# Rotary attention's scores: six rounded products from high and low parts in place of two fp32 products

## The chip, the cores and the metric

The kernel runs on one core of one Trainium2 chip. A core has a matrix engine (PE, with its weight loads shown as PEld), a vector engine (DVE), a scalar engine (ACT), GpSimd (POOL) and SyncE (SP), each with its own queue of instructions, which it takes in order. They wait for one another by semaphores only. The metric is device time in microseconds; lower is better.

## The reference

One layer stack on x of shape (16, 256, 128), fp32: causal attention with a position bias, an expert-choice feed-forward part, rotary attention, and the feed-forward part again, each added to x. The change touches the rotary attention alone:

```python
q, k, v = split_heads(q), split_heads(k), split_heads(v)   # 16 heads of 64, 256 tokens, 16 batches
q, k = (_rope(q), _rope(k))                                # turns the first 32 of the 64 dimensions
sim = jnp.einsum('bhid,bhjd->bhij', q, k) * SCALE
attn = jax.nn.softmax(sim, axis=-1)
out = jnp.einsum('bhij,bhjd->bhid', attn, v)
```

## The kernel before, in words

`build` runs four parts one after the other: `causal_attention` (names with a_), `expert_choice_ffn` (f_), `rotary_attention` (b_), and the feed-forward part again. The rotary part works on one batch at a time and in it on four groups (g = 0 to 3) of four heads, so it has 64 groups in all. Each engine runs its own Python function `iteration` for a batch: batch 0 written out, fourteen batches in a hardware loop of two, the last batch and one pass more written out.

The first 32 dimensions of the four heads of a group fill the 128 partitions (32 each), and so do the last 32. The first are turned (`rot`), the last are not (`flat`). In both, columns 0 to 255 are queries and 256 to 511 keys (W = 512).

The work is a software pipeline over groups. In the pass of group g:

- PE does `scores` of g, `attend_v` of g-2, the projections of g+2 (`project_rot`, `project_v`, `project_flat`), `transpose_p` of g-1 for its four heads, and in one group of each batch more: `transpose_x` of the next batch at g = 1 (X_AT), `project_out` of the batch before at g = 2 (Y_AT).
- `scores` (lines 1422 to 1433) multiplies in fp32: for each half t of the 128 query rows, for `rot` and then `flat`, for the four heads. Head i uses rows 32i to 32i+31 of the array and its own PSUM bank S[i]. It waits until `rot` and `flat` of g are there and until all exponentials of g-1 are done (they read the same banks).
- DVE does `greatest` (line 1617, four of them), then `copy_o`, `inverse` of the first two heads, `rotate` of g+2 (lines 1610 and 1611), and the copies of transposed probabilities of heads 0 and 3 of g-1 (line 1629). At g = 0 it also does the statistics and `prep_n` of the next batch (line 67).
- ACT does `exps` of heads 0, 1, 2 (line 1551), then `copy_v` (line 1538) and `copy_flat` (line 1544) of g+2, then `exps` of head 3, then the copies of heads 1 and 2 of g-1 (line 1558).
- POOL does `normalise` of heads 0 and 1 (line 1354), at g = 0 the small `prep_r` of the next batch (lines 60 and 62), then `turn` of g+2 (lines 1345 and 1348), then `normalise` of heads 2 and 3.

Before the first pass, POOL turns groups 0 and 1, and ACT makes `copy_flat` of groups 0 and 1 and `copy_v` twice.

Of the kernel before, what the change touches and what calls it, by code (L numbers as in the profile page):

```python
# [7 lines left out]
F32 = mybir.dt.float32  # L8
F32R = mybir.dt.float32r
# [7 lines left out]
N = 256  # L17
# [16 lines left out]
def need(eng, sem, value):  # L34

    if isinstance(value, int) and value <= 0:
        return
    eng.wait_ge(sem, value)
# [1205 lines left out]
def rotary_attention(nc, ctx, x, ident, wqk, wv, wout, bout, cos, sin):  # L1244
# [9 lines left out]
    def sb(name, shape, dt=F32):  # L1254
        return ctx.enter_context(nc.sbuf_tensor("b_" + name, shape, dt))

    def bank(name):
# [14 lines left out]
    swapped = [sb(f"swapped{u}", [128, W]) for u in range(2)]  # L1272
    scaled = [sb(f"scaled{u}", [128, W]) for u in range(2)]
    turned = sb("turned", [128, W])
    rot, flat = sb("rot", [128, GROUPS, W]), sb("flat", [128, GROUPS, W])
    v = [sb(f"v{u}", [128, NH, H * DH]) for u in range(2)]
    prob = [sb(f"prob{n}", [128, NH, N]) for n in range(8)]
    prob_t = [sb(f"prob_t{n}", [128, NH, N]) for n in range(8)]
# [2 lines left out]
    S = [bank(f"S{i}") for i in range(GH)]  # L1281
    K = [bank(f"K{i}") for i in range(4)]

    names = ("w0_loaded w1_loaded w2_loaded c_loaded pre hi split ready prep mv veps rstd xn xb xt xth xtl rp rv tu rot fp flat vp vs "
             "sc mx ex rc scaled tr pta ptv ot o y xadd")
    s = ctx.enter_context(semaphores(nc, "b_", names))
    LOOPS = (NB - 2) // 2
# [37 lines left out]
    @blk.gpsimd  # L1325
    def _(pool):
        nc.gpsimd.memset(consts[:, 0:1], EPS)
        nc.gpsimd.memset(consts[:, 1:2], -0.5).then_inc(s["ready"], 1)
        pool.wait_ge(s["ready"], 1)

        def prep_r(b):
            pool.wait_ge(s["mv"], b + 1)
            rstd_tiles(nc, pool, mv, consts, rstd, s["veps"], b + 1).then_inc(s["rstd"], 1)

        def prep_x(b):
            pool.wait_ge(s["xn"], b + 1)
            nc.gpsimd.tensor_tensor(x[:, bass.ds(2 * b, 2), :], x[:, bass.ds(2 * b, 2), :],
                                    b_all[:, :].rearrange("p (a d) -> p a d", a=1).broadcast_to([128, NH, D]),
                                    ALU.add).then_inc(s["xb"], 1)

        def turn(b, g):
            unit = GROUPS * b + g
            pool.wait_ge(s["rv"], unit + 1)
            need(pool, s["rot"], unit)
            nc.gpsimd.tensor_tensor(turned[:, :], swapped[g % 2][:, :], turn_s[:, :], ALU.mult).then_inc(s["tu"], 1)  # L1345
            pool.wait_ge(s["tu"], unit + 1)
            need(pool, s["sc"], unit - 3)
            nc.gpsimd.tensor_tensor(rot[:, g, :], scaled[g % 2][:, :], turned[:, :], ALU.add).then_inc(s["rot"], 1)  # L1348

        def normalise(b, g, i):  # L1350
            n, at = H * b + GH * g + i, GH * (g % 2) + i
            pool.wait_ge(s["rc"], PAIRS * b + (GH * g + i) // 2 + 1)
            r = r_sum[:, at, :].rearrange("p (t a) -> p t a", a=1).broadcast_to([128, NH, N])
            nc.gpsimd.tensor_tensor(prob[at][:, :, :], prob[at][:, :, :], r, ALU.mult).then_inc(s["scaled"], 1)  # L1354

        prep_r(0)
        pool.wait_ge(s["c_loaded"], 64)
        prep_x(0)
        for g in range(LEAD):
            turn(0, g)  # L1360

        def iteration(b, par, attend, prep):
            for g in range(GROUPS):
                if attend:
                    normalise(b, g, 0)
                    normalise(b, g, 1)
                if prep and g == 0:
                    prep_r(b + 1)
                if (u := group(b, par, g, LEAD, attend, prep)) is not None:
                    turn(u[0], u[2])  # L1370
                if attend:
                    normalise(b, g, 2)
                    normalise(b, g, 3)
                if prep and g == 1:
                    prep_x(b + 1)
        stepper(pool, iteration)

    @blk.tensor
    def _(pe):
# [41 lines left out]

        def scores(b, g):
            unit = GROUPS * b + g
            pe.wait_ge(s["rot"], unit + 1)
            pe.wait_ge(s["flat"], unit + 1)
            need(pe, s["ex"], GH * unit)
            for t in range(NH):
                for part, of in enumerate((rot, flat)):
                    for i in range(GH):
                        rows = slice(RD * i, RD * i + RD)  # L1430
                        last = nc.tensor.matmul(S[i][:, N * t:N * t + N], of[rows, g, 128 * t:128 * t + 128], of[rows, g, N:W],  # L1431
                                                start=(part == 0), stop=(part == 1))
            last.then_inc(s["sc"], 1)

        def transpose_p(b, g, i):
# [79 lines left out]
    @blk.scalar  # L1515
    def _(act):
        def split_w(part):
            cols = W_PARTS[part]
            act.wait_ge(s[f"w{part}_loaded"], 16)
            if part < 2:  # L1520
                queries = w_in[:, cols].rearrange("p (g k c) -> p g k c", k=2, c=128)[:, :, 0, :]
                nc.scalar.mul(queries, queries, SCALE).then_inc(s["pre"], 1)
                act.wait_ge(s["pre"], part + 1)
            nc.scalar.copy(w_hi[:, cols], w_in[:, cols]).then_inc(s["hi"], 1)

        split_w(0)

        def prep_t(b):
            act.wait_ge(s["xt"], b + 1)
            need(act, s["vp"], GROUPS * b)  # L1530
            need(act, s["rp"], GROUPS * b)
            need(act, s["fp"], GROUPS * b)
            nc.scalar.copy(xt_hi[:, :], K[0][:, 0:N]).then_inc(s["xth"], 1)

        def copy_v(b, par, c, bank_):
            act.wait_ge(s["vp"], GROUPS * b + c + 1)
            need(act, s["ot"], GROUPS * (b - 1))
            nc.scalar.copy(v[par][:, c // 2, 512 * (c % 2):512 * (c % 2) + 512], bank_[:, :]).then_inc(s["vs"], 1)

        def copy_flat(b, g, bank_):  # L1540
            unit = GROUPS * b + g
            act.wait_ge(s["fp"], unit + 1)
            need(act, s["sc"], unit - 3)
            nc.scalar.copy(flat[:, g, :], bank_[:, :]).then_inc(s["flat"], 1)

        def exps(b, g, i):
            n, at = H * b + GH * g + i, GH * (g % 2) + i
            act.wait_ge(s["mx"], n + 1)
            need(act, s["tr"], n - 7)
            for t in range(NH):  # L1550
                last = nc.scalar.activation(prob[at][:, t, :], S[i][:, N * t:N * t + N], ACT.Exp,  # L1551
                                            bias=shift[:, at, t:t + 1], accum_out=total[:, at, t:t + 1])
            last.then_inc(s["ex"], 1)

        def copy_p(b, g, i):
            act.wait_ge(s["tr"], H * b + GH * g + i + 1)
            need(act, s["ot"], GROUPS * b + g - 1)
            nc.scalar.copy(prob_t[GH * (g % 2) + i][:, :, :],
                           K[i][:, :].rearrange("p (k q) -> p k q", k=NH)).then_inc(s["pta"], 1)

        prep_t(0)
        split_w(1)
        split_w(2)
        copy_flat(0, 0, K[2])
        copy_flat(0, 1, S[2])
        copy_v(0, 0, 0, K[1])
        copy_v(0, 0, 1, S[1])

        def iteration(b, par, attend, prep):
            for g in range(GROUPS):  # L1570
                u = group(b, par, g, LEAD, attend, prep)
                if attend:
                    exps(b, g, 0)
                    exps(b, g, 1)
                    exps(b, g, 2)
                if u is not None:
                    copy_v(u[0], u[1], u[2], K[1])
                    copy_flat(u[0], u[2], K[2])
                if attend:
                    exps(b, g, 3)  # L1580
                if (n := group(b, par, g, -1, attend, prep)) is not None:
                    copy_p(n[0], n[2], 1)
                    copy_p(n[0], n[2], 2)
                if g == X_AT and prep:
                    prep_t(b + 1)
        stepper(act, iteration)

    @blk.vector
    def _(dve):
# [16 lines left out]
        def rotate(b, g, bank_):  # L1606
            unit = GROUPS * b + g
            dve.wait_ge(s["rp"], unit + 1)
            need(dve, s["rot"], unit - 1)
            nc.vector.tensor_tensor(scaled[g % 2][:, :], bank_[:, :], turn_c[:, :], ALU.mult)  # L1610
            nc.vector.stream_shuffle(swapped[g % 2][:, :], bank_[:, :], [i ^ 1 for i in range(32)]).then_inc(s["rv"], 1)  # L1611

        def greatest(b, g, i):
            n, at = H * b + GH * g + i, GH * (g % 2) + i
# [35 lines left out]
        rotate(0, 0, K[3])  # L1650
        split_w(2)
        rotate(0, 1, S[3])

        def iteration(b, par, attend, prep):
            for g in range(GROUPS):
# [15 lines left out]
                    inverse(b, g, 1)  # L1671
                if n is not None:
                    copy_p(n[0], n[2], 3)
                if prep and g == 0:
                    prep_n(b + 1)
                if g == X_AT and prep:
# [110 lines left out]
```

## Time and profile before

| | value |
|---|---|
| median of 3 runs | 1333.5 us (1331.98 to 1337.03) |
| the profiled execution's own time | 1333.17 us |
| its span, first to last instruction | 1331.3 us |
| granted PE clock, mean over the span | 0.973 |
| busy: PE / PEld | 1226.0 us (92%) / 981.8 us (74%) |
| busy: DVE / ACT / POOL | 928.8 (70%) / 773.8 (58%) / 769.5 us (58%) |
| rotary part, about | 515 to 1112 us of the span |

Busy time is time in which at least one instruction of the engine was running, so a PE that is busy nearly all the time may still be held up inside. An fp32 product of the program shows as two matmul records and two weight loads; a product of operands of type fp32r (rounded fp32) shows as one of each. PEclk, the granted clock, is 1.00 at the higher of the two levels (2.4 GHz) and 0.50 at the lower (1.2 GHz).

### The profile page before, as it was taken

What the parts mean: (1) busy time and instruction counts of PE and PEld (TensorE: products, weight loads), DVE (VectorE), ACT (ScalarE), POOL (GpSimd) and SP (SyncE); (2) the same over time, 40 slices, a digit from 0 to 9 for tenths busy, and PEclk for the clock granted to TensorE, in tenths of its full rate; (3) what the DMA queues carried; (4) which work ended last, traced back from release to release, by engine and by line L of the source; (5) the groups of instructions that cost most, each with busy time, mean ns of one, the idle gap of its engine ahead of it and who ended that gap; (6) DMA issues with size and microseconds to landing.
All of it is one profiled execution on the core that took longest, in us unless ns stands there. A gap on an engine that the chain in (4) does not pass through costs nothing. (4 is left out here: it accounts for less than half of the span.)

```text
span 1331.3 us, 37497 instructions
## 1 busy us (share of the span) xinstructions
PE 1226.0 (92%) x12970; PEld 981.8 (74%) x12970; DVE 928.8 (70%) x2979; ACT 773.8 (58%) x2157; POOL 769.5 (58%) x875
## 2 busy tenths in 40 slices
PE   5999999996989997899999999999999996989996
PEld 3666666665857886787877787888887874866886
DVE  3888888885574466777777777777777764575456
ACT  3888888884554312666676666666666663545320
POOL 4566665554463302777877777777877874444210
PEclk9999999997989998999999999999999998989998
DMA  8000000000002202000000000000000000001302
GB/s 152 2 1 0 0 0 0 0 1 18 2 24 80 83 6 84 1 1 2 1 0 0 0 0 0 0 0 0 0 0 0 0 1 17 2 25 56 90 22 66
DMA packets 32643, 24.63 MB, mean 18 GB/s; under 512 B 4107, under 2 KB 31148, under 8 KB 32556
## 3 DMA queue, kind: packets, MB, share of 16 engines
q1 hardware_dynamic: 30220, 21.95, 6.2%
q10 hardware_dynamic: 2336, 1.57, 0.7%
q8 instruction: 48, 0.79, 0.2%
q14 instruction: 39, 0.32, 0.1%
HBM read 21.02 MB, written 2.49 MB: 18 GB/s over the span
## 5 line engine op out<-in xcount | busy, mean ns | idle before, releaser
L1551 ACT ACTIVATE b_prob<-b_S,b_shift 128x256 f32<-128x256 f32 x512 | 236.8, 482 | 196.9 <-DVE b_shift L1617 196.9
L1354 POOL TENSOR_TENSOR b_prob<-b_prob,b_r_sum 128x512 f32<-128x512 f32 x256 | 260.7, 1039 | 126.7 <-DVE b_r_sum L1624 126.3
L1617 DVE TENSOR_REDUCE b_shift<-b_S 128x2 f32<-128x512 f32 x256 | 158.8, 682 | 62.7 <-PE b_S L1431 62.6
L235 POOL TENSOR_TENSOR a_prob<-a_prob,a_shift 128x256 f32<-128x256 f32 (+1 forms) x128 | 103.2, 827 | 115.4 <-DVE a_shift L507 115.4
L1440 PE MATMUL b_K<-identity,b_prob 128*128 128x128 f32 x1024 | 134.4, 277 | 6.5 <-DVE b_o_t L1636 3.4
L1440 PEld LDWEIGHTS b_K<-identity,b_prob 128*128 128x128 f32 x1024 | 111.5, 141 | 21.7 <-issue 12.4
L1455 PE MATMUL b_K<-b_prob_t,b_v 128*64 128x256 f32 x1024 | 124.7, 385 | 1.7 <-DVE b_prob_t L1629 1.7
L313 PE MATMUL a_K<-identity,a_prob 128*128 128x128 f32 x768 | 117.9, 280 | 7.9 <-DVE a_o L525 7.9
L1551 ACT ACTIVATION_READ_ACCUMULATOR b_prob<-b_S,b_shift 128x1 f32 x512 | 108.8, 213 | 0.0
L507 DVE CUSTOM_DVE_ANT_0 a_prob<-a_S,a_bias 128x256 f32<-128x256 f32 x256 | 107.5, 420 | 0.0
L1455 PEld LDWEIGHTS b_K<-b_prob_t,b_v 128*64 128x64 f32 x1024 | 68.3, 136 | 50.1 <-issue 20.5
L313 PEld LDWEIGHTS a_K<-identity,a_prob 128*128 128x128 f32 x768 | 84.6, 141 | 23.7 <-DVE a_o L525 14.7
L1629 DVE COPY b_prob_t<-b_K 128x512 f32<-128x512 f32 x128 | 87.9, 687 | 16.6 <-PE b_K L1440 10.7
L1014 POOL TENSOR_TENSOR f_w_w_lo<-f_w_w_in,f_w_w_hi 128x512 fp32r<-128x512 f32 x32 | 41.0, 1286 | 93.0 <-ACT f_w_w_hi L1010 93.0
L1165 DVE TENSOR_TENSOR f_e_hid<-f_e_act_g,f_e_U 128x512 f32<-128x512 f32 x64 | 44.0, 688 | 70.4 <-ACT f_e_act_g L1142 70.4
L1142 ACT ACTIVATE f_e_act_g<-f_e_G 128x512 f32<-128x512 f32 x64 | 38.3, 598 | 90.4 <-PE f_e_U L1195 90.4
L439 ACT COPY a_prob_t<-a_K 128x384 f32<-128x384 f32 x192 | 85.3, 480 | 9.0 <-PE a_K L313 8.8
L504 DVE CUSTOM_DVE_ANT_0 a_prob<-a_S,a_bias 128x128 f32<-128x128 f32 x256 | 72.6, 284 | 25.5 <-issue 25.5
L1431 PE MATMUL b_S<-b_rot 32*128 32x256 f32 x1024 | 85.8, 404 | 4.0 <-ACT b_prob L1551 3.4
L1348 POOL TENSOR_TENSOR b_rot<-b_scaled,b_turned 128x512 f32<-128x512 f32 x64 | 81.6, 1276 | 8.4 <-POOL b_turned L1345 6.7
L1345 POOL TENSOR_TENSOR b_turned<-b_swapped,b_turn_s 128x512 f32<-128x512 f32 x64 | 82.4, 1288 | 0.8 <-DVE b_swapped L1611 0.7
L1405 PE MATMUL b_K<-b_xt_hi,b_w_hi 128*128 128x256 f32 x252 | 78.2, 310 | 2.6 <-DVE b_xt_lo L1604 2.6
(225 smaller groups left out, 3230.5 us busy)
## 6 DMA issues: line engine op xcount, KB each, us to landing
f_w_w_in<-wg SPq DMA_DIRECT2D x32, 128.0 KB, 2.2
f_w_w_in<-wu SPq DMA_DIRECT2D x32, 128.0 KB, 2.3
f_w_w_down<-wd SPq DMA_DIRECT2D x32, 128.0 KB, 2.2
out<-tokens SPq DMA_DIRECT2D x1, 2048.0 KB, 8.7
a_bias<-a_bias_by_distance SPq DMA_DIRECT2D x16, 64.0 KB, 4.2
a_bias<-a_bias_by_distance ACTq DMA_DIRECT2D x16, 64.0 KB, 7.4
b_w_in<-b_wqk SPq DMA_DIRECT2D x1, 768.0 KB, 5.1
b_w_in<-b_wv SPq DMA_DIRECT2D x1, 512.0 KB
```

The source lines that it names most:

```text
L235: last = nc.gpsimd.tensor_tensor(two, two, shift[:, GH * (g % 2):GH * (g % 2) + 2, t:t + 1].broadcast_to([128, 2, cols.stop - cols.start]) ...
L313: last = nc.tensor.transpose(K[i][:, 128 * c:128 * c + 128], prob[g % 2][:, i, 128 * c:128 * c + 128], ident[:, :])
L439: nc.scalar.copy(prob_t[g % 2][i // 2][:, i % 2, :], K[i][:, 0:CAUSAL]).then_inc(s["pta"], 1)
L507: nc.vector.tensor_tensor_reduce(out=prob[g % 2][:, i, 128:CAUSAL], in0=S[i][:, 128:CAUSAL], in1=bias[:, g, i, :], scale=-SCALE, scalar=BI ...
L1345: nc.gpsimd.tensor_tensor(turned[:, :], swapped[g % 2][:, :], turn_s[:, :], ALU.mult).then_inc(s["tu"], 1)
L1354: nc.gpsimd.tensor_tensor(prob[at][:, :, :], prob[at][:, :, :], r, ALU.mult).then_inc(s["scaled"], 1)
L1431: last = nc.tensor.matmul(S[i][:, N * t:N * t + N], of[rows, g, 128 * t:128 * t + 128], of[rows, g, N:W], start=(part == 0), stop=(part == 1))
L1440: last = nc.tensor.transpose(K[i][:, N * kt + 128 * t:N * kt + 128 * t + 128], prob[at][:, t, 128 * kt:128 * kt + 128], ident[:, :])
L1455: last = nc.tensor.matmul(K[0][DH * e:DH * e + DH, N * p:N * p + N], v[par][:, kt, DH * h:DH * h + DH], prob_t[GH * (g % 2) + i][:, kt, :] ...
L1551: last = nc.scalar.activation(prob[at][:, t, :], S[i][:, N * t:N * t + N], ACT.Exp, bias=shift[:, at, t:t + 1], accum_out=total[:, at, t:t ...
L1617: nc.vector.tensor_reduce(shift[:, at, :], S[i][:, :].rearrange("p (t k) -> p t k", t=NH), AX.X, ALU.max, negate=True).then_inc(s["mx"], 1)
L1629: nc.vector.tensor_copy(prob_t[GH * (g % 2) + i][:, :, :], K[i][:, :].rearrange("p (k q) -> p k q", k=NH)).then_inc(s["ptv"], 1)
```

## The change

Each operand of the scores is kept as a high part, rounded to fp32r, and a low part, which is the value minus its high part, also as fp32r. The sum high x high + low x high + high x low takes the place of the fp32 product. For a group this makes 2 halves x 6 terms x 4 heads = 48 products in place of 16. Four new steps make the parts: `high_flat` and `high_rot` on ACT, `low_rot` on POOL, `low_flat` on DVE, each over 128x512. `rot` and `flat` become two buffers in place of four slots; the parts have two buffers each.

```diff
-    rot, flat = sb("rot", [128, GROUPS, W]), sb("flat", [128, GROUPS, W])
+    rot, flat = [sb(f"rot{u}", [128, W]) for u in range(2)], [sb(f"flat{u}", [128, W]) for u in range(2)]
+    rot_hi, rot_lo = ([sb(f"rot_{n}{u}", [128, W], F32R) for u in range(2)] for n in ("hi", "lo"))
+    flat_hi, flat_lo = ([sb(f"flat_{n}{u}", [128, W], F32R) for u in range(2)] for n in ("hi", "lo"))
...
 POOL:
+        def low_rot(b, g):
+            unit = GROUPS * b + g
+            pool.wait_ge(s["rot_h"], unit + 1)
+            need(pool, s["sc"], unit - 1)
+            nc.gpsimd.tensor_tensor(rot_lo[g % 2][:, :], rot[g % 2][:, :], rot_hi[g % 2][:, :].bitcast(F32),
+                                    ALU.subtract).then_inc(s["rot_l"], 1)
...
-        for g in range(LEAD):
-            turn(0, g)
+        turn(0, 0)
+        low_rot(0, 0)
+        turn(0, 1)
...
+                if (u := group(b, par, g, 1, attend, prep)) is not None:
+                    low_rot(u[0], u[2])
                 if (u := group(b, par, g, LEAD, attend, prep)) is not None:
                     turn(u[0], u[2])
...
 PE, scores:
-            pe.wait_ge(s["rot"], unit + 1)
-            pe.wait_ge(s["flat"], unit + 1)
+            pe.wait_ge(s["rot_l"], unit + 1)
+            pe.wait_ge(s["flat_l"], unit + 1)
             need(pe, s["ex"], GH * unit)
+            hi, lo = (rot_hi[g % 2], flat_hi[g % 2]), (rot_lo[g % 2], flat_lo[g % 2])
+            terms = [(hi[part], hi[part]) for part in range(2)] + [(lo[part], hi[part]) for part in range(2)] + \
+                    [(hi[part], lo[part]) for part in range(2)]
             for t in range(NH):
-                for part, of in enumerate((rot, flat)):
+                for n, (queries, keys) in enumerate(terms):
                     for i in range(GH):
                         rows = slice(RD * i, RD * i + RD)
-                        last = nc.tensor.matmul(S[i][:, N * t:N * t + N], of[rows, g, 128 * t:128 * t + 128], of[rows, g, N:W],
-                                                start=(part == 0), stop=(part == 1))
+                        last = nc.tensor.matmul(S[i][:, N * t:N * t + N], queries[rows, 128 * t:128 * t + 128], keys[rows, N:W],
+                                                start=(n == 0), stop=(n + 1 == len(terms)))
...
 ACT:
+        def high_flat(b, g):
+            unit = GROUPS * b + g
+            act.wait_ge(s["flat"], unit + 1)
+            need(act, s["sc"], unit - 1)
+            nc.scalar.copy(flat_hi[g % 2][:, :], flat[g % 2][:, :]).then_inc(s["flat_h"], 1)
+
+        def high_rot(b, g):
+            unit = GROUPS * b + g
+            act.wait_ge(s["rot"], unit + 1)
+            need(act, s["sc"], unit - 1)
+            nc.scalar.copy(rot_hi[g % 2][:, :], rot[g % 2][:, :]).then_inc(s["rot_h"], 1)
...
         copy_v(0, 0, 1, S[1])
+        high_flat(0, 0)
+        high_rot(0, 0)
...
                 if attend:
                     exps(b, g, 3)
+                if (u := group(b, par, g, 1, attend, prep)) is not None:
+                    high_flat(u[0], u[2])
+                    high_rot(u[0], u[2])
...
 DVE:
+        def low_flat(b, g):
+            unit = GROUPS * b + g
+            dve.wait_ge(s["flat_h"], unit + 1)
+            need(dve, s["sc"], unit - 1)
+            nc.vector.tensor_tensor(flat_lo[g % 2][:, :], flat[g % 2][:, :], flat_hi[g % 2][:, :].bitcast(F32),
+                                    ALU.subtract).then_inc(s["flat_l"], 1)
...
                 if n is not None:
                     copy_p(n[0], n[2], 3)
+                if (u := group(b, par, g, 1, attend, prep)) is not None:
+                    low_flat(u[0], u[2])
```

ACT, the end of one pass and the start of the next, before (`b_prob3` is head 3 of the group, `b_prob_t5` and `b_prob_t6` the transposed probabilities of heads 1 and 2 of the group ahead of it):

```order
L1551 ACTIVATE b_prob2,b_total<-b_S2,b_shift 128x256 x2
L1538 COPY b_v1<-b_K1 128x512
L1544 COPY b_flat<-b_K2 128x512
L1551 ACTIVATE b_prob3,b_total<-b_S3,b_shift 128x256 x2
L1558 COPY b_prob_t5<-b_K1 128x512
L1558 COPY b_prob_t6<-b_K2 128x512
L1551 ACTIVATE b_prob4,b_total<-b_S0,b_shift 128x256 x2
```

and now, at the same place (`b_flat0` is written for g+2, `b_flat_hi1` and `b_rot_hi1` are the high parts of g+1):

```order
L1578 ACTIVATE b_prob2,b_total<-b_S2,b_shift 128x256 x2
L1553 COPY b_v1<-b_K1 128x512
L1559 COPY b_flat0<-b_K2 128x512
L1578 ACTIVATE b_prob3,b_total<-b_S3,b_shift 128x256 x2
L1565 CAST b_flat_hi1<-b_flat1 128x512
L1571 CAST b_rot_hi1<-b_rot1 128x512
L1585 COPY b_prob_t5<-b_K1 128x512
L1585 COPY b_prob_t6<-b_K2 128x512
```

The two casts for the next group stand behind head 3's exponentials and ahead of the two copies.

POOL, one pass of batch 0, before:

```order
L1354 TENSOR_TENSOR b_prob0<-b_prob0,b_r_sum 128x512
L1354 TENSOR_TENSOR b_prob1<-b_prob1,b_r_sum 128x512
L1345 TENSOR_TENSOR b_turned<-b_swapped0,b_turn_s 128x512
L1348 TENSOR_TENSOR b_rot<-b_scaled0,b_turned 128x512
L1354 TENSOR_TENSOR b_prob2<-b_prob2,b_r_sum 128x512
L1354 TENSOR_TENSOR b_prob3<-b_prob3,b_r_sum 128x512
```

and now:

```order
L1363 TENSOR_TENSOR b_prob0<-b_prob0,b_r_sum 128x512
L1363 TENSOR_TENSOR b_prob1<-b_prob1,b_r_sum 128x512
L1356 TENSOR_TENSOR b_rot_lo1<-b_rot1,b_rot_hi1 128x512
L1347 TENSOR_TENSOR b_turned<-b_swapped0,b_turn_s 128x512
L1350 TENSOR_TENSOR b_rot0<-b_scaled0,b_turned 128x512
L1363 TENSOR_TENSOR b_prob2<-b_prob2,b_r_sum 128x512
L1363 TENSOR_TENSOR b_prob3<-b_prob3,b_r_sum 128x512
```

The subtraction for g+1 stands between the first two normalisations and the turn of g+2.

## Rows read from the trace of the kernel before

**Rows 1.** Busy time by stretch: us, then PE, PEld, DVE, ACT, POOL, clock, DMA

```profile
660.00:1100.00 440.00, 437.38 (x4266) 354.28 (x4267) 318.22 (x679) 280.70 (x976) 333.54 (x324) 1.00 0.00 0
```

**Rows 2.** PE in order of time: start, length, engine, line, out<-in; five passes

```profile
700.75 0.71 PE L1431 MATMUL b_S<-b_rot 32*128 32x256 f32 x8
...
708.77 0.71 PE L1431 MATMUL b_S<-b_rot 32*128 32x256 f32 x8
...
709.74 0.61 PE L1431 MATMUL b_S<-b_rot 32*128 32x256 f32 x8
710.17 0.61 PE L1431 MATMUL b_S<-b_flat 32*128 32x256 f32 x8
710.71 1.95 PE L1455 MATMUL b_K<-b_prob_t,b_v 128*64 128x256 f32 x16
...
714.80 2.14 PE L1440 MATMUL b_K<-identity,b_prob 128*128 128x128 f32 x16
716.87 0.71 PE L1431 MATMUL b_S<-b_rot 32*128 32x256 f32 x8
...
725.32 0.71 PE L1431 MATMUL b_S<-b_rot 32*128 32x256 f32 x8
...
736.90 0.71 PE L1431 MATMUL b_S<-b_rot 32*128 32x256 f32 x8
```

**Rows 3.** The other engines in the pass that starts at 708.77

```profile
710.95 2.48 DVE L1617 TENSOR_REDUCE b_shift<-b_S 128x2 f32<-128x512 f32 x4 [1.37 <-PE b_S L1431]
711.75 0.47 ACT L1551 ACTIVATE b_prob<-b_S,b_shift 128x256 f32<-128x256 f32 x1 [2.24 <-DVE b_shift L1617]
...
715.08 0.58 ACT L1544 COPY b_flat<-b_K 128x512 f32<-128x512 f32 x1
...
716.47 1.08 ACT L1558 COPY b_prob_t<-b_K 128x512 f32<-128x512 f32 x2
...
716.98 0.69 DVE L1629 COPY b_prob_t<-b_K 128x512 f32<-128x512 f32 x1 [0.17 <-PE b_K L1440]
```

**Rows 4.** Groups of like instructions: line, operation, count, busy us, mean ns

```profile
L1010 ACT CAST f_w_w_hi<-f_w_w_in 128x512 fp32r<-128x512 f32 x32 | 19.5, 611 | 12.8 <-DMA f_w_w_in<-wu 12.8
L1014 POOL TENSOR_TENSOR f_w_w_lo<-f_w_w_in,f_w_w_hi 128x512 fp32r<-128x512 f32 x32 | 41.0, 1286 | 93.0 <-ACT f_w_w_hi L1010 93.0
L1165 DVE TENSOR_TENSOR f_e_hid<-f_e_act_g,f_e_U 128x512 f32<-128x512 f32 x64 | 44.0, 688 | 70.4 <-ACT f_e_act_g L1142 70.4
```

**Rows 5.** Line 1239 alone in a stretch; and two fp32r products in a row

```profile
490.00:495.00 5.00, 5.00 (x190) 5.00 (x188) 1.00 0.01 3
...
714.44 0.28 PE L1405 MATMUL b_K<-b_xt_hi,b_w_hi 128*128 128x256 f32 x1
714.56 0.28 PE L1406 MATMUL b_K<-b_xt_lo,b_w_hi 128*128 128x256 f32 x1
```

**Rows 6.** DVE and POOL side by side, before the first pass

```profile
526.53 1.21 DVE L1644 TENSOR_TENSOR b_w_lo<-b_w_in,b_w_hi 128x1024 fp32r<-128x1024 f32 x1
526.72 2.17 POOL L1345 TENSOR_TENSOR b_turned<-b_swapped,b_turn_s 128x512 f32<-128x512 f32 x1 [0.66 <-DVE b_swapped L1611]
```

**Rows 7.** PE after idle time, in brackets; and three stretches with their clock

```profile
482.63 17.64 PE L1239 MATMUL f_c_Y<-f_eo_all,f_c_mix 32*128 32x128 f32 x562 [2.42 <-DVE f_c_mix L1222]
539.01 1.24 PE L1431 MATMUL b_S<-b_rot 32*128 32x256 f32 x8 [3.38 <-ACT b_prob L1551]
542.35 0.39 PE L1405 MATMUL b_K<-b_xt_hi,b_w_hi 128*128 128x256 f32 x1
1102.15 1.97 PE L1440 MATMUL b_K<-identity,b_prob 128*128 128x128 f32 x16 [1.33 <-DVE b_o_t L1636]
...
484.00:485.00 1.00, 1.00 (x28) 1.00 (x24) 1.00 (x4) 0.00 (x0) 0.00 (x0) 0.50 0.00 0
540.00:541.00 1.00, 1.00 (x16) 0.90 (x12) 1.00 (x2) 0.00 (x0) 0.94 (x1) 0.50 0.00 0
1103.00:1104.00 1.00, 1.00 (x11) 0.88 (x9) 0.71 (x2) 1.00 (x5) 1.00 (x2) 1.00 0.00 0
```

More of the change, by code:

```diff
@@ L1282, in rotary_attention @@
     K = [bank(f"K{i}") for i in range(4)]
-    names = ("w0_loaded w1_loaded w2_loaded c_loaded pre hi split ready prep mv veps rstd xn xb xt xth xtl rp rv tu rot fp flat vp vs "
+    names = ("w0_loaded w1_loaded w2_loaded c_loaded pre hi split ready prep mv veps rstd xn xb xt xth xtl rp rv tu rot rot_h rot_l fp flat flat_h flat_l vp vs "
              "sc mx ex rc scaled tr pta ptv ot o y xadd")
@@ L1346, in turn @@
             pool.wait_ge(s["tu"], unit + 1)
-            need(pool, s["sc"], unit - 3)
-            nc.gpsimd.tensor_tensor(rot[:, g, :], scaled[g % 2][:, :], turned[:, :], ALU.add).then_inc(s["rot"], 1)
+            need(pool, s["rot_l"], unit - 1)
+            nc.gpsimd.tensor_tensor(rot[g % 2][:, :], scaled[g % 2][:, :], turned[:, :], ALU.add).then_inc(s["rot"], 1)
+        def low_rot(b, g):
[4 more added lines that the diff above has]
+                                    ALU.subtract).then_inc(s["rot_l"], 1)
         def normalise(b, g, i):
@@ L1542, in copy_flat @@
             act.wait_ge(s["fp"], unit + 1)
-            need(act, s["sc"], unit - 3)
-            nc.scalar.copy(flat[:, g, :], bank_[:, :]).then_inc(s["flat"], 1)
+            need(act, s["flat_l"], unit - 1)
+            nc.scalar.copy(flat[g % 2][:, :], bank_[:, :]).then_inc(s["flat"], 1)
+        def high_flat(b, g):
[8 more added lines that the diff above has]
+            nc.scalar.copy(rot_hi[g % 2][:, :], rot[g % 2][:, :]).then_inc(s["rot_h"], 1)
         def exps(b, g, i):
@@ L1652, in _ @@
         rotate(0, 1, S[3])
+        low_flat(0, 0)
         def iteration(b, par, attend, prep):
```

## The prediction

> **What bounds the kernel now.** I read the busy times by stretch first: in 440 us of the rotary part PE is busy for 437.4, at clock 1.00, the other engines for 281 to 334 [rows 1]. The reader is to see a matrix engine that never rests. Then PE in order of time: the score blocks of five groups start at 700.75, 708.77, 716.87, 725.32 and 736.90 [rows 2], so the passes of g = 3, 0, 1, 2 last 8.02, 8.10, 8.45 and 11.58 us, 36.15 a batch; the last is long by the output projection of the batch before. Inside a pass: scores 1.94 us (708.77 to 710.71), transposes from 6.03 to 8.10 us after the start, and the next scores at once.
>
> But scores also wait for the last exponential. Against 708.77, the others stand so [rows 3]: reductions from 2.18, first exponential at 2.98, `copy_flat` at 6.31, and the next ACT work behind head 3's exponentials, the copies of line 1558, at 7.70. So the chain scores, maximum, exponentials ends at about 7.7, PE's own work at 8.1. Two limits 0.4 us apart, and new work at the end of the chain will show.
>
> **The score block, now 48 products.** Before, a round of four heads (one term, one half) steps by 0.43 us (709.74 to 710.17 [rows 2]); four rounds are 1.72, the other 0.22 is the start and the drain. An fp32r product of 256 columns steps by 0.12 us over the whole array (714.44 to 714.56 [rows 5]). From below, if four row groups still run side by side as well as line 1239, another product with 32 rows a head: 190 records in 5.00 us, 26.3 ns each [rows 5], so 48 x 26.3 ns = 1.26, with 0.22 about 1.5. From above, if the row groups of fp32r products take turns: 48 x 0.12 + 0.22 = 6.0. I take 1.54, since line 1239 is the nearest row by shape (it has half the columns, but as fp32). PE gains 0.40 a group.
>
> The trace shows that line 1239 keeps up a weight load and a product of 128 columns every 26 ns, 105 ns for a row group [rows 5]. The Trainium skill, TensorE: Matmul & The Clock Gate, The mechanism, says that a weight load overlaps running matmuls only when its row group differs; with LDWEIGHTS (loading the stationary operand) at 107 ns for 128 columns each round would be load plus product, and my estimate from the page is 12 x 0.23 + 0.22 = 3.0 us in place of 1.54. By that rule line 1239 could not do what the row shows, so the trace disagrees, and I leave the sum as it is.
>
> **The high parts, on ACT.** A cast of 128x512 from SBUF takes 611 ns [rows 4]; two copies in a row take 1.08 [rows 3], so the second starts 0.5 behind the first. From 7.70: both done at 7.70 + 0.54 + 0.61 = 8.85. They stand behind head 3's exponentials, on the chain. Behind them wait the two copies of line 1558, which `attend_v` needs only after the next scores: free.
>
> **The low part of rot, on POOL.** 1.29 us, by the same operation at line 1014 [rows 4]. It waits for `high_rot`, so 8.93 to 10.21 with 0.08 for the signal. Queued behind it on POOL are the turn of g+2 and two normalisations (2 x 1.29 + 2.04 = 4.6 us), done about 4 us into the next pass, where PE's transposes want them at 6: free. POOL's whole queue of a pass, 8.0 us (four normalisations 4.1, turn 2.6, the new 1.3), still fits into one of 10.6.
>
> **The low part of flat, on DVE.** 0.69 us (line 1165 [rows 4]). DVE gets to it after the copy that starts at 8.21 and ends at 8.90 [rows 3]; its input is there by 8.3. So it wants to start at 8.90, POOL's at 8.93. Both read two SBUF tensors. In the rows before the first pass such a pair meets: the DVE subtraction runs 526.53 to 527.74, and the POOL product that starts at 526.72 takes 2.17 us [rows 6] where this shape takes 1.29 [rows 4], 0.88 longer for an overlap of 1.02. So it is held until DVE is done. Priced at 0.69 a group: the later of the two ends at 10.90 whichever goes first. Bounds: 0, if they miss each other, and 0.69 + 1.29 = about 2.0, if DVE loses to the subtraction and again to the turn behind it.
>
> What hangs on the rule: the Trainium skill, SBUF — State Buffer, Who interferes with whom, has it that a DVE instruction with two SBUF inputs contends with a GpSimd instruction that reads SBUF, and that the loser fully blocks. With it a group costs 0.69 more than without; rows 6 side with it.
>
> **The sum per pass.** The next scores start at about 10.90 + 0.10 - 0.40 (shorter scores move the chain) = 10.6. PE's own work ends at 7.6 to 8.05, so PE idles for 2.55 to 3.0. Increments: g = 3: 10.6 - 8.02 = 2.58; g = 0: 2.50; g = 1: 2.15; at g = 2 PE's work lasts 11.58 - 0.40 = 11.18 and covers the chain: -0.40. A batch: +6.83. Fifteen batches: 102. The last has g = 0 and 1 alike (+4.65) and no next groups to prepare at g = 2 and 3 (-0.8): +3.9. Ahead of the first pass the two casts and the subtraction are exposed once: +2.5. Together +109.
>
> **The clock.** In this trace PE's clock was lost after gaps of 2.42 us (0.50 at 484) and 3.38 us (0.50 at 540), and kept at 1.00 after 1.33 us [rows 7]. The new gaps, 47 of them, lie between the two that lost it. What it costs: after the 3.38 gap the score block took 542.35 - 539.01 = 3.34 us, 1.40 more than 1.94 [rows 2, 7], and scores are on the chain. Bounds: none of the 47, and all, 66 us. I take half, 33, as a gap of 2.42 is hardly enough by the rows and the losses need not follow each gap.
>
> Total: the span 1331.3 + 109 + 33 = 1473; around it the profiled execution has 1.9 more (1333.17), so 1475. The median of the runs, 1333.5, is 0.3 above the profiled execution: nothing to add.
>
> **Rivals.**
> 1. The chain without the meeting of DVE and POOL and without loss of clock: 109 - 47 x 0.69 = 77, so 1410. For it: 0.03 us decide who meets whom, and shorter gaps (1.9 to 2.3) lie under 2.42. Against: both end near 8.9 in every pass.
> 2. DVE loses twice, gaps become 4 us, and the clock goes each time: 109 + 47 x 1.3 + 66 = 236, so 1569. For it: the turn is queued right behind the subtraction on POOL. Against: DVE is ready first by the rows.
> 3. fp32r row groups take turns: 6.0 us in place of 1.54, and then g = 2 grows too. 64 x 4.46 = 285 on top of 109, with no gain from PE anywhere: about 1730 with the clock kept for the most part. For it: no row here shows fp32r products in row groups. Against: line 1239 runs its row groups side by side with the same number and shape of weights.
> 4. Faster: the parts never end last. If ACT made them in its idle time before the exponentials (it waits 2.24 us for DVE at 711.75 [rows 3]), PE alone would set the pass and 64 x 0.40 = 26 us would go: 1308. It decides at the point where the low parts are ready by 7.7 us. Against: ACT takes its queue in order, and the casts are written behind head 3's exponentials.
>
> **How the numbers follow.** Forecast (exposed chain with meeting, half the clock): chance 0.58, 1475, its own range 1435 to 1515. Rival 1: 0.14. Rival 2: 0.13. Rival 3 or something between it and the forecast: 0.09. Rival 4: 0.04. The rest, 0.02, is no change. The range goes from just under rival 1 up to just short of rival 2, 1403 to 1560, and leaves out rivals 3 and 4 and part of 2. A difference of 0.5%, 7 us, is about what a measurement of this kernel can tell from no change. Slower 0.94, same 0.02, faster 0.04.
>
> **What would show it.** Score blocks of about 1.5 us from start to `attend_v`; score starts 10.6 apart at g = 3, 0, 1 and 11.2 at g = 2; idle time of PE before the score line of 2.5 to 3 us, put down to the low part of rot on POOL or that of flat on DVE, some 130 us in all; ACT's first cast right behind head 3's exponentials; one of the two subtractions longer than 0.69 or 1.29 by the other; a granted clock at 0.5 in some of the passes. Score blocks of 3 us or more at clock 1.00 would make the first term wrong; gaps under 1 us, the chain; a clock of 1.00 throughout, the last term.

## The result and the profile after

The kernel after takes 1484.15 us (median of 4 runs, 1482.43 to 1493.88), the kernel before 1333.24 us in the same session: ratio 1.114, 95% interval 1.112 to 1.117. The forecast of 1475 and its range hold the time. The terms of the sum do not all hold: the chain and the clock came out smaller than forecast, and one cost was not in the sum at all.

The page of the kernel after, from its parts on costly groups (line, engine, operation, out<-in, count, then busy us, mean ns, idle time before them and what ended it) and on queues (packets, MB, share):

```profile
span 1483.8 us, 40067 instructions
PE 1245.4 (84%) x13994; PEld 1004.1 (68%) x13994; DVE 986.4 (66%) x3043; ACT 843.4 (57%) x2285; POOL 873.6 (59%) x939
L1446 PE MATMUL b_S<-b_rot_hi 32*128 32x256 f32 x512 | 47.6, 357 | 129.1 <-POOL b_rot_lo L1356 129.1
L1356 POOL TENSOR_TENSOR b_rot_lo<-b_rot,b_rot_hi 128x512 fp32r<-128x512 f32 x64 | 103.8, 1622 | 79.6 <-ACT b_rot_hi L1571 79.6
q8 instruction: 104, 1.70, 0.5%
```

PE now idles 129.1 us ahead of the scores, all of it put down to the low part of `rot` on POOL (some 130 us were forecast). The last line is the queue that brings instructions; before the change it was `q8 instruction: 48, 0.79, 0.2%`. The forecast has no term for it.

The stretch of [rows 1] again, and two stretches of 1 us (columns as there; the third last number is the clock):

```profile
660.00:1100.00 440.00, 357.43 (x3923) 292.65 (x3922) 290.77 (x585) 263.88 (x850) 326.12 (x296) 0.92 0.01 2
...
715.00:716.00 1.00, 1.00 (x32) 1.00 (x28) 0.00 (x0) 0.00 (x0) 0.92 (x2) 0.58 0.00 0
716.00:717.00 1.00, 1.00 (x18) 0.78 (x16) 0.06 (x1) 0.00 (x0) 1.00 (x2) 0.50 0.00 0
```

PE is busy for 357 of 440 us where it was for 437, and its clock is 0.92 where it was 1.00: after the gap that ends at 714.43 it falls to 0.50.

Next PE in order of time over two batches, the starts of the score blocks (compare [rows 2]), idle time before them in brackets:

```profile
704.14 0.39 PE L1446 MATMUL b_S<-b_rot_hi 32*128 32x256 f32 x4
...
714.43 0.39 PE L1446 MATMUL b_S<-b_rot_hi 32*128 32x256 f32 x4 [2.58 <-POOL b_rot_lo L1356]
...
726.29 0.39 PE L1446 MATMUL b_S<-b_rot_hi 32*128 32x256 f32 x4 [2.58 <-POOL b_rot_lo L1356]
...
736.60 0.39 PE L1446 MATMUL b_S<-b_rot_hi 32*128 32x256 f32 x4 [2.37 <-POOL b_rot_lo L1356]
...
747.87 0.39 PE L1446 MATMUL b_S<-b_rot_hi 32*128 32x256 f32 x4
...
758.54 0.39 PE L1446 MATMUL b_S<-b_rot_hi 32*128 32x256 f32 x4 [2.96 <-POOL b_rot_lo L1356]
...
759.35 0.30 PE L1446 MATMUL b_S<-b_rot_hi 32*128 32x256 f32 x4
759.47 0.38 PE L1446 MATMUL b_S<-b_flat_hi 32*128 32x256 f32 x4
761.30 0.59 PE L1446 MATMUL b_S<-b_rot_hi,b_rot_lo 32*128 32x256 f32 x4 [1.45 <-issue]
```

The passes that start at 704.14, 714.43, 726.29 and 736.60 last 10.29, 11.86, 10.31 and 11.27 us. The 11.86 is a 10.4 with a lost clock: the same pass of an earlier batch, with its clock kept, takes 10.44 (576.95 to 587.39). The next batch takes longer, and its score block at 758.54 has something new: after 32 of its 48 products PE stops for 1.45 us in the middle of the block, released by nothing that the profile shows ("issue"). This comes once in two batches, and PE's loop (`stepper`) goes round once in two batches: seven rounds, six jumps back to its start, six stops of 1.16 to 1.55 us. The view of waits has them in one line (us in total, times, longest):

```profile
PE b_S L1446 <- issue: 8.1, 6, 1.6
```

Last, the other engines where the chain ends, in the pass that starts at 704.14:

```profile
711.43 0.62 ACT L1565 CAST b_flat_hi<-b_flat 128x512 fp32r<-128x512 f32 x1
711.94 0.63 ACT L1571 CAST b_rot_hi<-b_rot 128x512 fp32r<-128x512 f32 x1
...
712.49 0.68 DVE L1649 TENSOR_TENSOR b_flat_lo<-b_flat,b_flat_hi 128x512 fp32r<-128x512 f32 x1
...
712.65 1.64 POOL L1356 TENSOR_TENSOR b_rot_lo<-b_rot,b_rot_hi 128x512 fp32r<-128x512 f32 x1 [1.47 <-ACT b_rot_hi L1571]
```

The casts run behind head 3's exponentials, then DVE starts its subtraction, then POOL; POOL's takes 1.64 where the same operation at line 1014 took 1.29 [rows 4], and PE starts 0.14 after it, at 714.43.

### The profile page after: what moved, and what is told of

Read it like the earlier page. It is cut to its first block and busy times, and to the rows that moved or that the text cites. A ratio compares the mean times of both kernels' runs of the same rounds, so it can differ in the third digit from the quotient of the medians.

```text
span 1483.8 us, 40067 instructions
## 1 busy us (share of the span) xinstructions
PE 1245.4 (84%) x13994; PEld 1004.1 (68%) x13994; DVE 986.4 (66%) x3043; ACT 843.4 (57%) x2285; POOL 873.6 (59%) x939
## 3 DMA queue, kind: packets, MB, share of 16 engines
q10 hardware_dynamic: 2336, 1.57, 0.7%
## 5 line engine op out<-in xcount | busy, mean ns | idle before, releaser
L1446 PE MATMUL b_S<-b_rot_hi 32*128 32x256 f32 x512 | 47.6, 357 | 129.1 <-POOL b_rot_lo L1356 129.1
L1356 POOL TENSOR_TENSOR b_rot_lo<-b_rot,b_rot_hi 128x512 fp32r<-128x512 f32 x64 | 103.8, 1622 | 79.6 <-ACT b_rot_hi L1571 79.6
L1470 PE MATMUL b_K<-b_prob_t,b_v 128*64 128x256 f32 x1024 | 147.4, 438 | 1.8 <-DVE b_prob_t L1668 1.8
L1455 PE MATMUL b_K<-identity,b_prob 128*128 128x128 f32 x1024 | 129.7, 276 | 4.4 <-DVE b_o_t L1675 3.4
L1446 PEld LDWEIGHTS b_S<-b_rot_hi 32*128 32x128 f32 x512 | 28.1, 204 | 142.5 <-issue 122.0
L1470 PEld LDWEIGHTS b_K<-b_prob_t,b_v 128*64 128x64 f32 x1024 | 77.7, 157 | 50.5 <-issue 21.5
```

What stands on the lines that cost most here:

```text
L1356: nc.gpsimd.tensor_tensor(rot_lo[g % 2][:, :], rot[g % 2][:, :], rot_hi[g % 2][:, :].bitcast(F32), ALU.subtract).then_inc(s["rot_l"], 1)
L1455: last = nc.tensor.transpose(K[i][:, N * kt + 128 * t:N * kt + 128 * t + 128], prob[at][:, t, 128 * kt:128 * kt + 128], ident[:, :])
L1470: last = nc.tensor.matmul(K[0][DH * e:DH * e + DH, N * p:N * p + N], v[par][:, kt, DH * h:DH * h + DH], prob_t[GH * (g % 2) + i][:, kt, :] ...
```

## The experiments

Theory after the two traces: 150.9 us are an exposed chain (casts, subtractions), the lost clock, and stops at the start of PE's loop. Rivals: the products themselves cost the time; the work on ACT, DVE and POOL costs it wherever it is written; the loop costs the same in both kernels. All were timed in three rounds (the control in five) beside the kernel before, whose median was 1332.9 to 1333.3.

| run | median us | ratio to before (95%) |
|---|---|---|
| parts_alone | 1492.26 | 1.120 (1.117 to 1.124) |
| six_alone | 1364.55 | 1.025 (1.022 to 1.028) |
| filled | 1472.10 | 1.106 (1.102 to 1.110) |
| unrolled_pe | 1450.64 | 1.090 (1.086 to 1.095) |
| filled_u | 1429.04 | 1.072 (1.069 to 1.074) |
| before_u | 1329.60 | 0.998 (0.997 to 1.000) |
| no_low_flat_u | 1420.19 | 1.065 (1.062 to 1.067) |
| no_low_rot_u | 1377.88 | 1.034 (1.030 to 1.037) |
| four_terms | 1443.20 | 1.082 (1.078 to 1.085) |
| early_all_u | 1387.73 | 1.041 (1.039 to 1.043) |
| early_queries_u | 1365.37 | 1.024 (1.022 to 1.027) |
| rounded_once | 1290.70 | 0.969 (0.966 to 0.971) |

### The products or the parts

**The parts made and waited for, the scores as before (parts_alone):**

```diff
-            terms = [(hi[part], hi[part]) for part in range(2)] + ...
+            terms = [(rot[g % 2], rot[g % 2]), (flat[g % 2], flat[g % 2])]
```

> The parts without the six products: casts and subtractions as in the changed kernel, PE waits for the low parts, but multiplies rot and flat in fp32 as before (the parts are made and not read). Theory: the exposed chain stays and the score block is 0.31 longer, the stall inside the score block at the loop's start goes or shrinks: 1484 + 15 - 15, 1475 to 1500. Rival (the six products are what costs): 1335 to 1360.

Measured 1492.26, in the expected range and longer than the whole change: 16 fp32 products behind the same wait. The gaps are the same 2.58 and 2.37, the score block 1.94. The parts alone are enough for the loss. The instruction queue shows `q8 instruction: 47, 0.77, 0.2%`, and no score block stops halfway.

**The 48 products without parts (six_alone):** `rot` and `flat` are written once as fp32r and all six terms read them; casts and subtractions are gone.

```diff
+            hi = lo = (rot[g % 2], flat[g % 2])
```

> The six products without the parts: rot and flat are written as fp32r, once, and all six terms read these two (the low parts are left out, so the scores are three times a rounded product). Casts and subtractions are gone. Theory: PE bounds the pass again and gains 0.31 a pass (score block 1.63 for 1.94): 1333 - 20 = 1313, up to 1325 if PE's longer code costs stalls of its own. Rival (the six products are what costs): above 1400.

Measured 1364.55, some 40 us above the expectation. Passes of 7.64, 7.77 and 11.28 show the gain of about 0.3 us a block that was expected. But at each of the six jumps back of PE's loop one pass takes 10.5 to 10.9 in place of 7.64, with 2.8 to 3.3 us of idle time ahead of its block, and the next 11.3 to 12.4 in place of 7.77: 43.7 us in all. The groups of this trace by line, then its first lines at a loop's start:

```profile
L1434 PE MATMUL b_S<-b_rot 32*128 32x256 f32 x1536 | 106.5, 304 | 29.6 <-issue 14.1 <-POOL b_rot L1348 11.4 <-ACT b_prob L1554 3.4
...
714.72 0.39 PE L1434 MATMUL b_S<-b_rot 32*128 32x256 f32 x4 [2.90 <-POOL b_rot L1348]
...
717.30 0.59 PE L1434 MATMUL b_S<-b_rot 32*128 32x256 f32 x4 [1.30 <-issue]
```

So the stop belongs to the 48 products, and not to the parts; it comes with 104 packets in the instruction queue, as in the kernel after.

There is a second, smaller loss. The pass of g = 1 takes 7.92 us in the batches that begin with a jump, and 9.57 in the others, 1.1 more than the 8.45 before. DVE's line 67 at the end of g = 0 stands in front of the maxima. In the other batches its two instructions run beside POOL's turn and take 2.65 us, and the maxima start 3.6 us after the scores (683.26); in the batch behind the jump at 714.72 they take 1.12:

```profile
684.30 2.65 DVE L67 TENSOR_SCALAR b_xn<-tokens,b_mv,b_rstd 128x128 f32 x2 [0.23 <-POOL b_rstd L62]
686.87 2.47 DVE L1620 TENSOR_REDUCE b_shift<-b_S 128x2 f32<-128x512 f32 x4
...
727.21 1.12 DVE L67 TENSOR_SCALAR b_xn<-tokens,b_mv,b_rstd 128x128 f32 x2
```

### PE's loop, and its clock

**PE's loop written out (unrolled_pe):**

```diff
-        stepper(pe, iteration)
+        for b in range(NB + 1):
+            iteration(b, b % 2, b < NB, b < NB - 1)
```

> The changed kernel with PE's hardware loop written out as 17 passes over batches, all else alike. In six or seven places, one in two batches, the changed kernel's PE stops for 1.45 us in the middle of a score block with nothing to wait for, at the start of the loop's body. Theory (the jump back costs a fetch of instructions): these stops go, and with them one loss of clock each: 7 x (1.8 + 1.5) = 23 us, about 1461. Rival (PE takes its instructions too fast for the fetch, wherever it is in the code): the stops stay or grow, 1484 or more.

Measured 1450.64, 33.5 less than after and 10 below the expected 1461. No stop is left, and the passes are 10.13, 10.28, 10.14 and 11.21 where the clock holds.

**The same edit in the kernel before (before_u)**, as a control:

> The kernel before, with the matrix engine's loop over pairs of batches written out (the other engines keep theirs). Control for the unrolled kernels. Theory (fetches at the loop's start come from the loop body of the kernel after, which is too long): the kernel before had no stop there, so only the loop's own register work goes, 0 to 0.15 us a pass: 1324 to 1334 us, passes 7.9 to 8.1. Rival (the loop costs 34 us whatever the body): about 1300.

Measured 1329.60, ratio 0.998 with an interval that touches 1: worth 0 to 5 us. Passes are 7.96, 8.03, 8.45, 11.52. So of the 33.5 some 30 belong to the loop with the 48 products in it. The stops themselves are 8.1 us of it and the longer gaps ahead of these blocks 3.1; the rest goes with the lower clock (0.92 against 0.96 from 560 to 1080 us), which no run holds apart from the stops. What the rows show: a block has 16 products and 16 weight loads more than before, so a pair of batches has 8 x 32 = 256 instructions more; the queue brought 56 packets more, about 9 for each of the loop's six jumps back; PE stops once at each. The kernel before, parts_alone and four_terms (below) have 32 loads and 32 products a block, 47 or 48 packets and no such stop, though their loops jump back as often. The number of packets alone isn't the sign: before_u has 82 and unrolled_pe 90, for longer code, and neither stops. That the longer body no longer stays in PE's instruction buffer and is fetched again is my reading of this; no view shows the buffer.

The Trainium skill, Runtime: NRT & Kernel Launch, Instruction fetch mechanics, states that a taken branch to a target outside the buffered instructions makes the engine wait for a fetch. The trace agrees for the kernel after: 1.45 us in the block and about 0.4 more ahead of it at 758.54.

**PE kept busy in the gap (filled):** 14 products into a score bank that the true scores then overwrite, issued before PE waits for the low parts.

```diff
+            need(pe, s["ex"], GH * unit)
+            if g != Y_AT + 1 and not (isinstance(b, int) and b == 0 and g == 0):
+                for _ in range(14):
+                    nc.tensor.matmul(S[0][:, 0:N], w_hi[:, 0:128], w_hi[:, 128:128 + N], start=True, stop=True)
```

> The changed kernel, with 14 extra fp32r products of 256 columns over the whole array ahead of the wait for the low parts, in the three passes of a batch in which PE idles (they write a bank that the scores then overwrite, and nothing is left out). 14 x 0.12 = 1.7 us fill most of a gap of 2.4 to 2.6 us. Theory (exposed chain plus lost clock): the clock stays at 1.00, score starts stay 10.3 apart at g = 3, 0 and 1, and the losses of clock of the changed kernel, some four in two batches at about 1.55 us, go: 1484 - 46 = about 1438. Rival (the low clock costs nothing, since the chain waits for the other engines anyway): within 5 us of 1484. Rival (PE's own time is the bound): slower than 1484.

Measured 1472.10, which fits none of the three. Inside the batches it did what it should (gaps 0.63 to 0.84, clock 1.00, passes 10.22, 10.35, 10.21, 11.28), but the loop's body became longer still, and the stops at its start grew:

```profile
754.50 0.85 PE L1439 MATMUL b_S<-b_w_hi 128*128 128x256 f32 x5 [3.10 <-issue]
757.46 2.08 PE L1439 MATMUL b_S<-b_w_hi 128*128 128x256 f32 x9 [2.11 <-issue]
```

Two effects at once, so the next run has no loop.

**Both edits (filled_u):**

> The changed kernel with both: PE's loop written out, and 14 extra products filling most of PE's gap (nothing left out). Written out alone it took 1450.6, filled alone 1472.1. Theory (two separate losses: fetch at the loop's start, and clock): the clock stays near 1.00 in the rotary part and every batch takes the clean 41.8 us (10.1, 10.3, 10.1, 11.2) in place of 36.15: 1333 + 15 x 5.6 + 6 = about 1423, 1418 to 1430. Rival (the clock is not what is left): 1440 to 1450.

Measured 1429.04, as expected. The stretch from 560 to 1080 us, first of unrolled_pe:

```profile
560.00:1080.00 520.00, 430.06 (x4951) 358.17 (x4950) 364.45 (x734) 331.86 (x1071) 408.15 (x373) 0.96 0.01 2
```

and of filled_u:

```profile
560.00:1080.00 520.00, 490.64 (x5621) 422.41 (x5618) 374.40 (x758) 342.63 (x1111) 421.07 (x386) 1.00 0.01 2
```

The clock goes from 0.96 to 1.00 with 14 useless products a pass, and 21.6 us go with it. What is left against before_u, 1429.0 - 1329.6 = 99.4, is the chain.

### The parts of the chain

**Without DVE's subtraction (no_low_flat_u):** on unrolled_pe, with the high part of `flat` read where its low part was.

```diff
-            hi, lo = (rot_hi[g % 2], flat_hi[g % 2]), (rot_lo[g % 2], flat_lo[g % 2])
+            hi, lo = (rot_hi[g % 2], flat_hi[g % 2]), (rot_lo[g % 2], flat_hi[g % 2])
```

> The written-out changed kernel without the subtraction on DVE (the low part of flat is left out, its high part is read in its place). Theory (DVE's subtraction holds POOL's for 0.35 us of its 1.64): POOL's takes 1.28 everywhere, the pass shrinks by 0.35 at g = 3, 0, 1, the gap to 2.15, so fewer losses of clock: 1450.6 - 17 less up to 25 for the clock, 1408 to 1434. Rival (no meeting: 1.64 is what this subtraction costs): POOL's stays at 1.64, 1450.

Measured 1420.19. POOL's subtraction, by line, in this kernel:

```profile
L1356 POOL TENSOR_TENSOR b_rot_lo<-b_rot,b_rot_hi 128x512 fp32r<-128x512 f32 x64 | 81.0, 1266 | 71.9 <-ACT b_rot_hi L1572 71.9
```

1266 ns in place of 1555 in unrolled_pe (1622 in after): the meeting of the two subtractions is real, and costs 0.3 us here and 0.35 in after. The passes of g = 3 and 1 go from 10.13 and 10.14 to 9.83 and 9.82, that of g = 0 only from 10.28 to 10.06. That makes 0.84 a batch, some 13 us. The clock is 0.99 here against 0.96, and the other 17 of the 30 us fit that, though no run holds it apart.

**Without POOL's subtraction (no_low_rot_u):** the same for `rot`.

> The written-out changed kernel without the subtraction on POOL (the low part of rot is left out, its high part is read in its place). Theory: PE then waits for DVE's subtraction, which ends 1.1 us before POOL's does, so the gap falls from 2.5 to about 1.4 us and the clock stays: 1450.6 - 47 x 1.1 - 27 = about 1372, 1365 to 1395. Rival (POOL's wait is only the last of many equal ones): above 1430.

Measured 1377.88, in the expected range. Passes 9.06, 9.20, 9.06, 11.22, each gap pass 1.07 shorter than in unrolled_pe (in every second batch that of g = 1 is 9.58, behind a line 67 of 2.67 us); clock 1.00. Two of the gaps in this trace:

```profile
609.57 0.39 PE L1436 MATMUL b_S<-b_rot_hi 32*128 32x256 f32 x4 [1.43 <-DVE b_flat_lo L1640]
618.78 0.39 PE L1436 MATMUL b_S<-b_rot_hi 32*128 32x256 f32 x4 [1.43 <-ACT b_rot_hi L1562]
```

With POOL's part gone, DVE's part and ACT's cast are late by 1.4 us: the subtraction on POOL is the longest link, not the only one.

**High times low left out (four_terms):** the loop stays, 32 products a block in place of 48; the product of the high parts of one side with the low parts of the other is not computed.

> The changed kernel, PE's hardware loop as it was, with four terms in place of six (high x low is left out): 32 products a pass, which makes PE's loop body as long as in the kernel before. Theory (the body of 48 products is too long to be kept, so it is fetched again each time round): 48 or so instruction packets on that queue in place of 104, no stop inside a score block, score block 1.63 - 0.47 = 1.16: 1450.6 - 47 x 0.47 - 17 x 0.3 = about 1424, 1410 to 1440. Rival (each jump back costs the same, however long the body): stops stay, 1484 - 30 = 1454 or more, 104 packets.

Measured 1443.20, just above the expected range. The block takes 1.15 us, passes 9.80, 9.95, 9.82 and 10.81, the gaps are 2.58 and 2.37 as in after, the queue line reads `q8 instruction: 47, 0.77, 0.2%`, and no block stops. But the clock is lost as often (0.92 from 560 to 1080 us, as in the kernel after). A shorter block moves the chain by its own length and leaves the gap as it was.

### Order or amount of work

**Parts made early (early_all_u):** on unrolled_pe, the casts moved to the start of ACT's pass, the subtractions to the start of POOL's and DVE's. The work is the same. ACT's piece (the lines go out again further down):

```diff
+                if (u := group(b, par, g, 1, attend, prep)) is not None:
+                    high_flat(u[0], u[2])
+                    high_rot(u[0], u[2])
```

> The kernel after with PE's loop written out and the parts of the next group made at the start of each engine's pass rather than behind head 3's exponentials (ACT), the normalisations before (POOL) and the copies (DVE). Same work, other order. If it is the order that exposes the chain of casts and subtraction (theory): the gap of 2.5 ahead of the scores nearly goes, passes 8 to 9 set by PE (7.7), ACT and POOL (8.5): 1330 to 1370. If the amount of work on the engines is what costs (rival): no better than 1430 to 1450.

Measured 1387.73: 62.9 less than unrolled_pe with the same instructions, but 18 above the expected range. PE no longer idles ahead of the scores. It idles later, as the timeline of a slow pass shows (score starts at 621.77 and 633.67):

```profile
622.87 2.66 DVE L67 TENSOR_SCALAR b_xn<-tokens,b_mv,b_rstd 128x128 f32 x2 [0.31 <-POOL b_rstd L62]
...
625.40 2.49 POOL L1363 TENSOR_TENSOR b_prob<-b_prob,b_r_sum 128x512 f32<-128x512 f32 x2
625.45 1.54 DVE L1650 TENSOR_TENSOR b_flat_lo<-b_flat,b_flat_hi 128x512 fp32r<-128x512 f32 x1
...
626.91 2.47 DVE L1657 TENSOR_REDUCE b_shift<-b_S 128x2 f32<-128x512 f32 x4
...
630.04 3.48 PE L1455 MATMUL b_K<-identity,b_prob 128*128 128x128 f32 x16 [2.42 <-DVE b_o_t L1676]
```

DVE's subtraction now stands in front of the maxima, and in this pass the two instructions of line 67 stand there too. They take 2.66 us and it takes 1.54 beside POOL (0.70 on average in after, 1.30 here), the maxima start 5.1 us after the scores, and `b_o_t`, for which the transposes wait, ends behind them. The passes before it took 7.56 and 8.53, this one takes 11.90.

**The same with half the low parts and 32 products (early_queries_u):**

> As early_all_u, with low parts of the queries' columns alone (half of each subtraction) and so two rounded products in place of three, 32 in a block: the product of high queries' part and low keys' part is left out. Score block 1.15 us, POOL's queue 0.5 a pass shorter. If PE sets the pass again: 8.05 - 0.8 = 7.25 and 1300 to 1320; if POOL or a meeting of DVE and POOL sets it, 1320 to 1350.

Measured 1365.37, above both expected ranges: the same stalls of 11 to 12 us in single passes, beside passes of 7.09 and 8.10. Even with less to do on every engine the parts stay slower than plain fp32 by 2.4%.

**No parts at all (rounded_once):** the kernel before, with `rot` and `flat` written as fp32r, one product per term. It computes less: scores from once rounded operands.

> The kernel before with rot and flat written as rounded fp32r and nothing else: one rounded product per term, 16 in place of 16 fp32 products, no parts made. It computes scores to the precision of one rounding only. Score block 4 x 0.12 + 0.22 = 0.7 us against 1.94; PE's own work in a pass 8.05 - 1.24 = 6.8; the chain scores, maximum, exponentials 7.7 - 1.24 = 6.5, so PE still sets the pass or nearly: 64 x -1.2 = -77, about 1257; if the chain or the normalisations on POOL (6.7 a pass) take over, up to 1300.

Measured 1290.70, 3.1% faster than before, and about half of the gain that PE's own work would allow. Passes are 7.00, 7.03, 8.25, 11.26. PE in one pass:

```profile
574.20 0.39 PE L1431 MATMUL b_S<-b_rot 32*128 32x256 f32 x4
...
575.15 1.95 PE L1455 MATMUL b_K<-b_prob_t,b_v 128*64 128x256 f32 x16 [0.20 <-DVE b_prob_t L1629]
...
579.71 0.65 PE L1440 MATMUL b_K<-identity,b_prob 128*128 128x128 f32 x4 [0.32 <-POOL b_prob L1354]
580.74 1.58 PE L1440 MATMUL b_K<-identity,b_prob 128*128 128x128 f32 x12 [0.38 <-ACT b_v L1538]
```

With a block of 0.95 us, 0.20 of it idle, PE waits a little for DVE, POOL and ACT in each pass; none of them alone sets it. It beats both kernels only where one rounding of the operands is enough; no version with the parts beat the kernel before.

## Why the prediction was right, and where it was not

**Direction and mechanism: right.** The chain is exposed in every pass but g = 2, where PE's own work covers it (11.27 against 11.18 forecast). Its stations fell where the working put them, less the 0.40 by which scores were taken to shorten: first cast at 7.29 after the score start (forecast 7.30), POOL's start at 8.51 (8.53). early_all_u shows that the place in the queues matters: same work, 63 us less.

**Score block: mis-sized.** 1.63 against 1.54. A round of four heads steps by 0.12 us, as full-array fp32r products do [rows 5], not by 4 x 26.3 ns. The row groups do run side by side, so rival 3 (6.0 us) is out; so is the 3.0 us that came from the Trainium skill's rule on weight loads (TensorE: Matmul & The Clock Gate, The mechanism), as the block took 1.63.

**Meeting of DVE and POOL: right, price half.** 0.35 against 0.69 (0.31 in the written-out kernels: 1.57 us against 1.27). I priced it as if POOL waited for all of DVE's subtraction. POOL started 0.16 behind DVE (712.65 against 712.49), so only 0.52 us of DVE's 0.68 were left to lie beside it, of which it lost 0.35. The pair of [rows 6] had lost less than its overlap too, 0.88 of 1.02. The Trainium skill's SBUF — State Buffer, Who interferes with whom, calls the use of the shared pair of ports an exclusive lock; the trace agrees that they meet, and shows a loss smaller than the overlap. This is why passes take 10.3 and not 10.6, and a batch with its clock kept 42.3 (10.29, 10.44, 10.31, 11.27; +6.2) and not +6.83.

**Sum of the chain: 109 forecast, 99 measured** (filled_u against before_u). By passes: (41.82 - 35.97) x 15 = 88, the last batch and the start the rest. The two sizes above explain the difference: 47 x (0.69 - 0.31) = 18 less for the meeting, 64 x 0.09 = 6 more for the block, 97.

**Clock: 33 forecast, 21.6 measured** (filled_u against unrolled_pe). That it is lost in some passes and not in others was right; half was a choice, and two thirds of that was nearer. It is not a fixed price of a gap: parts_alone has the same gaps with longer blocks, and its mean batch is 45.8 us (seven batches in 320.9 us) against some 43.6 where the clock holds (10.61, 10.76, 10.61, 11.60), 2.2 a batch; in unrolled_pe it is 21.6 over sixteen batches, 1.4.

**Not foreseen: PE's loop.** Some 30 us, with the clock that the stops cost. The step that failed is the cost of the 48 products. I counted their time on the array and not that they are 16 loads and 16 products more in a loop's body, and none of the rows is of the instruction queue.

So 109 + 33 = 142 was forecast and 99 + 22 + 30 = 151 found: two terms too large by 21, one missing by 30. That the total came within 10 us is in part luck: the errors were opposite. Of the rivals, 1 (no meeting, no clock loss, 1410) is out as a mechanism, since both came, at half and two thirds of their price; its chain of 77 us is further from the 99 measured than the forecast's 109. Rival 2 is out, since DVE's subtraction starts first and takes its usual 0.68 us; 4 fell with the casts behind the exponentials, as forecast.

## What to carry to other kernels

Splitting an operand into high and low parts puts a cast and a subtraction between its producer and the product; ask first where in each engine's queue they stand, since the same instructions cost 58 us (1387.7 - 1329.6) at the start of the pass and 121 (1450.6 - 1329.6) at its end. Where a change makes a hardware loop's body longer, compare the instruction queue's packets before and after, and look for idle time with no releaser inside a block that waits for nothing; it is the second that tells, as code written out has more packets too and no stop. A kernel whose PE never rests has two things to lose when a wait appears, the wait and the clock behind it.

## What the runs showed of the hardware that I had not expected

- PE stopped for 1.16 to 1.55 us in the middle of a block without any wait, once at each of its loop's six jumps back, when the body grew by 256 instructions (104 packets in the instruction queue against 48). With still more in it (filled, 111 packets) the stops at one jump were 3.10 and 2.11. Written out, the same code (90 packets) ran without a stop.
- 16 loads with 16 products fewer left the gaps at 2.58 and the clock at 0.92; 14 products that nobody reads, put into the gap, brought it to 1.00.
- DVE's line 67, which reads one tensor of 128 columns, slows down beside POOL too: one of its instructions takes 0.33 us at the least and 1.42 at the most in the kernel before. Its groups by line, in the kernel before and after:

```profile
L67 DVE TENSOR_SCALAR b_xn<-tokens,b_mv,b_rstd 128x128 f32 (+1 forms) x32 | 24.9, 816 | 5.0 <-POOL b_rstd L62 5.0
```

```profile
L67 DVE TENSOR_SCALAR b_xn<-tokens,b_mv,b_rstd 128x128 f32 (+1 forms) x32 | 38.6, 1245 | 1.2 <-POOL b_rstd L62 1.2
```

  From 816 to 1245 ns, with nothing changed in it. In the slow passes of six_alone and early_all_u two of them take 2.65 and 2.66 us while POOL runs its products, in front of the maxima.
